# Sixteen of a tile's 88 top-8 removals move from VectorE to ScalarE and GpSimd, and the expert pairs take turns in runs of four rounds

## The chip, the cores and the metric

The kernel runs on one core of one Trainium2 chip. The metric is the device time of one execution in microseconds, as the median of several runs of the same program. The engines are written as in the profile: PE is TensorE's matmuls and PEld its weight loads, DVE is VectorE, ACT is ScalarE, POOL is GpSimd, SP is SyncE, which here only issues DMAs.

## What is computed

A small vision tower: 64 images are cut into 14 x 14 patches and embedded to 197 tokens of 192 numbers, one linear attention layer (no softmax) is added, then one feed-forward layer with 16 experts. The feed-forward layer has nearly all the work. For every token and every expert it sorts the 96 largest of 192 gate features, gathers the token's own values at those places, weights them and runs them through the expert:

```python
pe = softmax(posembed @ pos_w + pos_b, axis=-1)
y = _moe_mlp(hidden_states, sg_w, su_w, sd_w)
for i in range(E):                                   # E = 16
    gate_feature = hidden_states * pe[i] @ gate_w + gate_b   # D = 192
    gate_weight, gate_idx = jax.lax.top_k(gate_feature, K)   # K = 96
    gate_weight = softmax(gate_weight, axis=-1)
    gathered = jnp.take_along_axis(hidden_states, gate_idx, axis=-1)
    y = y + _moe_mlp(gathered * gate_weight, eg_w[i], eu_w[i], ed_w[i])
yn = layernorm(y) * ln_g + ln_b
return silu(yn @ m1_w + m1_b) @ m2_w + m2_b
```

## The kernel before

`phase_a` embeds the first two images. `phase_b` works on tiles of 128 tokens, 99 of them (`TILES`), in a software pipeline: body k sorts tile k on VectorE, gathers for tile k-1 and finishes the experts of tile k-2; while k < 62 it also embeds one more image (`with_image`). Bodies 0 to 2, 61, 62, 99 and 100 are written out; the others stand in two loops of two bodies each (`steps`, L676), with images (3 to 60) and without (63 to 98). Each engine has its own instruction list in program order, and they meet by semaphores only.

**The sort, VectorE.** The 16 experts are eight pairs, each with its 2 x 192 features in `g`. A sort step (`sort_round`, L1494) is one round of one pair: `max` takes the eight largest of each expert (MAX8), `max_index` finds their places (MATCH_VALUE_LOAD and FIND_INDEX8), and `match_replace` (MATCH_VALUE_LOAD and MATCH_REPLACE8) overwrites them with `LOWEST`, so that the next round finds the next eight. There are 12 rounds (`ROUNDS`), and the last needs no removal: 96 steps and 88 removals of a pair per tile. The pairs are sorted one after another, all 12 rounds of one before the next. `start` (L1476) opens a tile: it waits for the end of the last sort and writes `nmax` (L1480), on which ScalarE waits for the start of its next body. VectorE also makes a few reciprocals for the others, at fixed steps: of the softmax sums (`reciprocal_totals`), of the experts' norm (`norm_reciprocal`, `rstd`) and of an image's two norms (`rdev`).

**The gather chain, rounds.** PE, ACT and POOL go through 48 rounds per body (`UNITS`). In round r:
- PE: `broadcast(r)`, two matmuls into `pair`, of which there is one buffer, so it waits for `mark(r-1)`; `candidates(r-1)`, three into `p_cand`; `accumulate(r-3)`, one float32 matmul (two passes) into `acc`, which needs `kept(r-3)`.
- ACT: `mark(r)` (L1187, 128x1024 out of PSUM), `copy_candidates(r-1)` (L1193).
- POOL: `keep(r-1)` (L1392), marks times candidates, in the one of `DEEP` buffers `cand`.

Around these, tables of round numbers place the rest, and `MISC` sets the order in which all of it uses the one PSUM bank `p_misc`:
- `BLOCK_ROUNDS`: 18 expert blocks, mostly in odd rounds: `hidden` and `down` on PE (L989, L1001), Silu and a copy on ACT (`act`, L1291 and L1292), a product on POOL (L1387).
- `X_ROUND` and `GATE_ROUNDS`: the next tile's tokens are transposed (`xt`), and the eight gate products of the next tile are made (L915) and copied into `g` by ACT (`copy_gates`, L1161), each once VectorE has sorted that pair (`s_gf`).
- Indices of a tile are turned into matmul operands in three parts of 512: `float_index` (ACT, L1172), `split_index` (POOL, L1362, L1365, L1367), `cast_index` (ACT, L1179, L1181), then `place_terms` (DMAs from SP). Part c is needed by `broadcast` from round 16c on. Parts 0 and 1 are made in body k itself (floats in rounds 21 and 39, splits 22 and 40, casts 24 and 42), part 2 at the start of the next body (float and split ahead of round 0, cast in round 2).
- In round 2, ACT has the 16 Exp of the softmax (L1284); in rounds 24 and, with an image, 3 and 27 a Sqrt; each change between Silu, Exp and Sqrt is an ACT_TABLE_LOAD.
- `evict` (rounds 19, 35, 48) and `normalise` (11, 13, 15, 17), the four batches of transposed gathered values, and the image's stages (`IMAGE_ROUNDS`).

## Time and profile before

| | |
|---|---|
| median of 3 runs | 17405.56 us (17403.56 to 17408.1) |
| profiled execution | 17402.34 us, its span 17400.5 us |
| PE busy | 15135.9 us (87%), 67368 instructions |
| DVE busy | 16954.1 us (97%), 92582 |
| ACT busy | 11916.2 us (68%), 21908 |
| POOL busy | 9411.8 us (54%), 9182 |
| granted TensorE clock, mean | 0.949 |

Busy time is the union of an engine's instructions, and PE's is pipelined, so its 87% is not 87% of its peak. DVE's groups (MAX8, FIND_INDEX8, MATCH_REPLACE8 and their value loads) overlap each other by a quarter: the time of a step is read from start to start. The waits are listed by the engine that waits and by what ended the wait. An idle time has a price only where the idle engine is the one that the others wait for.

### The profile page before, as it was taken

Reading aid. Unit: us, or ns where it says so; the run is one execution under the profiler, and the core shown is the slowest. Engines: PE = TensorE matmul, PEld = TensorE weight load, DVE = VectorE, ACT = ScalarE, POOL = GpSimd, SP = SyncE. Lnnn points to the kernel's source line nnn. Section 1 sums busy time; section 2 is a strip of 40 time slices with the busy share of each in tenths; the row PEclk is TensorE's granted clock in tenths of the full one; section 3 lists DMA queues with packets and bytes.
Section 4 is the critical chain, followed back from the end, with each engine's and each line's share of the span. In section 5 each row is a group of like instructions: output and inputs, shape, how many; then the busy total and the mean of one; then the engine's idle time right before and its main releaser. Section 6 shows DMA issues by size and latency. Waiting matters only on the chain.

```text
span 17400.5 us, 331481 instructions
## 1 busy us (share of the span) xinstructions
PE 15135.9 (87%) x67368; PEld 8978.9 (52%) x67368; DVE 16954.1 (97%) x92582; ACT 11916.2 (68%) x21908; POOL 9411.8 (54%) x9182
## 2 busy tenths in 40 slices
...
GB/s 42 18 22 19 22 19 22 19 21 19 22 19 21 19 22 19 21 19 21 19 20 20 21 19 20 13 14 14 13 14 15 12 15 12 15 12 15 13 15 11
DMA packets 750830, 317.39 MB, mean 18 GB/s; under 512 B 583923, under 2 KB 663635, under 8 KB 748179
## 3 DMA queue, kind: packets, MB, share of 16 engines
...
## 4 chain that ended last, share of the span: by engine, by line
PE 41%; DVE 39%; ACT 9%; issue 6%; POOL 4%; ACTq 0%; POOLq 0%; DVEq 0%; DMA 0%; another core or an unknown queue 0%
DVE idx L1505 14%; DVE g L1516 13%; PE acc L953 11%; DVE w L1502 11%; PE p_cand L940 7%; PE p_h L989 4%; PE p_y L1001 4%; PE p_misc L915 3%; PE pair L927 3%; PE pair L928 3%; ACT marks L1187 2%; ACT w L1284 2%; PE p_misc L1037 2%; POOL squares L1362 1%; POOL squares L1365 1%
## 5 line engine op out<-in xcount | busy, mean ns | idle before, releaser
L1392 POOL TENSOR_TENSOR cand<-marks,cand 128x512 f32<-128x512 bf16 x4728 | 5483.4, 1162 | 6168.5 <-ACT cand L1193 6162.6
L1505 DVE FIND_INDEX8 idx<-w,g 128x8 uint16<-128x192 f32 x19008 | 6457.3, 352 | 0.0
L1187 ACT ACTIVATE marks<-pair,slot_bias 128x1024 bf16<-128x1024 f32 x4728 | 5248.7, 1110 | 1145.1 <-PE pair L928 1134.3
L1516 DVE MATCH_REPLACE8 g<-w,g 128x192 f32<-128x192 f32 x17424 | 5838.9, 343 | 0.0
L1502 DVE MAX8 w<-g 128x8 f32<-128x192 f32 x19008 | 5790.8, 346 | 0.0
L953 PE MATMUL acc<-cand,gather 128*128 128x512 f32 x9456 | 4898.4, 601 | 588.4 <-ACT gat L1199 303.0
L940 PE MATMUL p_cand<-marks,xbd 128*128 128x512 bf16 x14184 | 3950.1, 388 | 0.0
L1193 ACT ACTIVATE cand<-p_cand 128x512 f32<-128x512 f32 x4728 | 2799.2, 592 | 14.5 <-PE p_cand L940 14.4
L953 PEld LDWEIGHTS acc<-cand,gather 128*128 128x128 f32 x9456 | 1786.8, 193 | 1450.4 <-POOL cand L1392 436.6
L927 PE MATMUL pair<-terms,pick 128*128 128x512 bf16 x4728 | 1859.9, 393 | 630.5 <-ACT marks L1187 522.0
L940 PEld LDWEIGHTS p_cand<-marks,xbd 128*128 128x128 bf16 x14184 | 1407.0, 99 | 1764.6 <-issue 173.1
L915 PE MATMUL p_misc<-gatew,xt 96*128 96x384 f32 (+1 forms) x3196 | 1327.6, 542 | 751.5 <-ACT gwt L1207 694.9
L989 PEld LDWEIGHTS p_h<-gwt,w_gu 96*96 96x96 f32 x12672 | 1557.8, 163 | 802.0 <-issue 793.4
L928 PE MATMUL pair<-terms,pick 128*128 128x512 bf16 x4728 | 1844.5, 390 | 0.0
L989 PE MATMUL p_h<-gwt,w_gu 96*96 96x128 f32 x12672 | 1647.9, 273 | 6.5 <-ACT act L1292 5.1
L1001 PEld LDWEIGHTS p_y<-w_dn,act 96*128 96x128 f32 x6336 | 1124.2, 190 | 763.6 <-issue 732.2
L1387 POOL TENSOR_TENSOR act<-act 96x256 f32<-96x256 f32 x1782 | 1289.7, 724 | 385.7 <-ACT act L1292 385.4
L1291 ACT ACTIVATE act<-p_h 96x256 f32<-96x256 f32 x1782 | 675.6, 379 | 1171.1 <-PE p_h L989 1008.5
L1505 DVE MATCH_VALUE_LOAD idx<-w,g 128x8 f32 x19008 | 1382.6, 73 | 0.0
L1516 DVE MATCH_VALUE_LOAD g<-w,g 128x8 f32 x17424 | 1337.8, 77 | 0.0
L1001 PE MATMUL p_y<-w_dn,act 96*128 96x192 f32 x6336 | 1296.1, 326 | 1.8 <-POOL act L1387 1.8
L915 PEld LDWEIGHTS p_misc<-gatew,xt 96*128 96x128 f32 (+1 forms) x3196 | 638.3, 209 | 1086.0 <-ACT gwt L1207 715.8
...
## 6 DMA issues: line engine op xcount, KB each, us to landing
...
xin<-x_scratch SPq DMA_DIRECT2D x100, 96.0 KB, 1.9
...
```

What stands on the lines that cost most here:

```text
L915: mm = nc.tensor.matmul(p_misc[:, 0:2 * D], xt[0:HALF + f, f, :], gatew[0:HALF + f, f, 2 * q * D:2 * (q + 1) * D], start=f == 0, stop=f == 1)
L927: nc.tensor.matmul(pair[:, 0, :], pick[:, grp, :], terms[c][:, half, 0, :], start=True, stop=True)
L940: mm = nc.tensor.matmul(p_cand[:, u % 2, :], xbd[:, m, u % n].rearrange("p a b -> p (a b)"), marks[u % RING][:, 0, :], start=m == 0, stop= ...
L953: nc.tensor.matmul(acc[:, :], gather[:, first:first + 128], cand[u % DEEP][:], start=grp == 0, stop=grp == last).then_inc(s_acc, 1)
L989: mm = nc.tensor.matmul(p_h[0:HALF, m * 128:(m + 1) * 128], w_gu[:, e, m * HALF:(m + 1) * HALF], gwt[(e // BATCH) % 2][:, e % BATCH, :], s ...
L1001: mm = nc.tensor.matmul(p_y[:, 0:D], act_s[b % 2][:, 0, f * 128:(f + 1) * 128], wd, start=b == 0 and f == 0, stop=b == BLOCKS - 1 and f == 1)
L1187: nc.scalar.activation(marks[u % RING][:], pair[:], ACT.Relu, bias=slot_bias[:], scale=-1.0).then_inc(s_hot, 1)
L1193: nc.scalar.activation(cand[u % DEEP][:], p_cand[:, u % 2, :], ACT.Copy).then_inc(s_cs, 1)
L1392: nc.gpsimd.tensor_tensor(cand[u % DEEP][:], marks[u % RING][:, 1, :], cand[u % DEEP][:], ALU.mult).then_inc(s_kept, 1)
L1502: nc.vector.max(tops[i], feats[i]).then_inc(s_sort, 1)
L1505: op = nc.vector.max_index(idx[:, 2 * pair + i, 8 * r:8 * r + 8], tops[i], feats[i])
L1516: nc.vector.match_replace(feats[i], tops[i], feats[i], LOWEST).then_inc(s_sort, 1)
```

## The change

Of the 11 removals of each pair, those of rounds 3 and 7 (`KILLS`, 16 per tile) are no longer VectorE's:
- VectorE does `max` and `max_index` of such a round and tells `s_offer`. It goes to another pair.
- ACT, `compare(n)`: Sign of (the eighth value minus each feature) for both experts into `below`, and the limit from the eighth's place into `limit`.
- POOL, `remove(n)`: `fate = below + place`, one addition over 128 x 2 x 192.
- ACT, `decide(n)`, one round later: Relu(limit - 2^127 fate), huge where the feature is to go, zero elsewhere; equal values go by place.
- POOL, `apply(n)`: subtracts it from `g` and tells `s_kill`, on which VectorE's next `max` of this pair waits.

So that there is time for this, the pairs take turns (`ORDER`): four of them in runs of four rounds, 0, 1, 2, 3, 0, 1, ..., then 4 to 7. A pair comes back 12 steps after it was left. Kill n of run m stands in rounds 2(m+1)+1 (compare, remove) and the next one (decide, apply).

As four pairs end at about the same time, the rest moves: the gates of pairs 0 to 3 are made in rounds 20, 23, 26 and 28 of the body before, those of pairs 4 to 7 in rounds 3, 4, 6 and 7 of the tile's own body; index part 0 is found after pairs 0 to 2 and made in rounds 25, 26 and 28, parts 1 and 2 both in the next body (floats ahead of round 0 and in round 5, splits 1 and 6, casts 3 and 8). `DEEP` goes from 6 to 4.

```diff
-DEEP = 6
+DEEP = 4
+HUGE = 2.0 ** 127
-X_ROUND, EXP_ROUND, SHARED_ROUND = 5, 2, 18
-GATE_ROUNDS = [8, 14, 20, 26, 32, 38, 44, 3]
+X_ROUND, EXP_ROUND, SHARED_ROUND = 10, 2, 18
+GATE_ROUNDS = [20, 23, 26, 28, 3, 4, 6, 7]
-PART_PAIRS, FOUND_ROUND = [3, 6], 2
-SPLIT_ROUNDS = [22, 40]
-FLOAT_ROUNDS = [21, 39]
-CAST_ROUNDS, LAST_CAST_ROUND = [24, 42], 2
+STREAMS = [[0, 4], [1, 5], [2, 6], [3, 7]]
+RUN = 4
+ORDER = [(pairs[s // ROUNDS], s % ROUNDS + j) for s in range(0, 2 * ROUNDS, RUN) for pairs in STREAMS for j in range(RUN)]
+KILLS = [(pair, r) for pair, r in ORDER if r % RUN == RUN - 1 and r < ROUNDS - 1]
+KILL_ROUNDS = [2 * (ORDER.index(kill) // RUN + 1) + 1 for kill in KILLS]
+LATE_FLOAT_ROUND, LATE_SPLIT_ROUNDS, LATE_CAST_ROUNDS = 5, [1, 6], [3, 8]
+FLOAT_ROUND, SPLIT_ROUND, CAST_ROUND = 25, 26, 28
...
+                def compare(k, parity, n):
+
+                    pair, r = KILLS[n]
+                    act.wait_ge(s_offer, len(KILLS) * k + n + 1)
+                    wait(act, s_lost, len(KILLS) * k + n)
+                    for i in range(2):
+                        nc.scalar.activation(below[:, i, :], g[:, 2 * pair + i, :], ACT.Sign, scale=-1.0,
+                                             bias=w[parity][:, 2 * pair + i, 8 * r + 7:8 * r + 8])
+                    nc.scalar.activation(limit[:], idx[:, 2 * pair:2 * pair + 2, 8 * r + 7], ACT.Identity,
+                                         scale=HUGE / WIDE, bias=half_place[:]).then_inc(s_below, 1)
+
+                def decide(k, n):
+
+                    act.wait_ge(s_fate, len(KILLS) * k + n + 1)
+                    for i in range(2):
+                        op = nc.scalar.activation(fate[:, i, :], fate[:, i, :], ACT.Relu, scale=-HUGE,
+                                                  bias=limit[:, i:i + 1])
+                    op.then_inc(s_lost, 1)
...
+                    def remove(n):
+
+                        wait(pool, s_kill, n)
+                        pool.wait_ge(s_below, len(KILLS) * k + n + 1)
+                        nc.gpsimd.tensor_tensor(fate[:], below[:], place[:].unsqueeze(1).to_broadcast([128, 2, D]),
+                                                ALU.add).then_inc(s_fate, 1)
+
+                    def apply(n):
+
+                        pair, _ = KILLS[n]
+                        both = slice(2 * pair, 2 * pair + 2)
+                        pool.wait_ge(s_lost, len(KILLS) * k + n + 1)
+                        nc.gpsimd.tensor_tensor(g[:, both, :], g[:, both, :], fate[:], ALU.subtract).then_inc(s_kill, 1)
...
+                        if gathers(k) and u in LATE_SPLIT_ROUNDS:
+                            split_index(k - 1, 1 + LATE_SPLIT_ROUNDS.index(u))
+                        if sorts(k) and u == SPLIT_ROUND:
+                            split_index(k, 0)
+                        if sorts(k) and u in KILL_ROUNDS:
+                            remove(KILL_ROUNDS.index(u))
+                        if sorts(k) and u - 1 in KILL_ROUNDS:
+                            apply(KILL_ROUNDS.index(u - 1))
                         if gathers(k):
                             if 1 <= u < PARTS * groups_of(k) + 1:
                                 keep(u - 1)
...
+                        if (pair, r - 1) in KILLS:
+
+                            dve.wait_ge(s_kill, KILLS.index((pair, r - 1)) + 1)
+                        elif r:
+
+                            dve.wait_ge(s_sort, done["replaced", pair, i])
                         nc.vector.max(tops[i], feats[i]).then_inc(s_sort, 1)
...
-                        if r < ROUNDS - 1:
+                        if r < ROUNDS - 1 and (pair, r) not in KILLS:
                             nc.vector.match_replace(feats[i], tops[i], feats[i], LOWEST).then_inc(s_sort, 1)
...
+                            if ORDER[step] == (2, 0):
+
+                                wait(dve, s_flt, PARTS * (k - 1) + 2)
+                                nc.vector.tensor_copy(carrier[:], eps[:])
```

VectorE in the loop without images, steps 2 to 4 of a tile. Before, the removals of the first pair go on:

```order
L1502 MAX w<-g 128x8 x2
L1505 MAX_INDEX idx<-w,g 128x8 x2
L1516 MATCH_REPLACE g<-w,g 128x192 x2
L1502 MAX w<-g 128x8 x2
L1505 MAX_INDEX idx<-w,g 128x8 x2
L1516 MATCH_REPLACE g<-w,g 128x192 x2
```

Changed:

```order
L1576 MAX w<-g 128x8 x2
L1581 MAX_INDEX idx<-w,g 128x8 x2
L1595 MATCH_REPLACE g<-w,g 128x192 x2
L1576 MAX w<-g 128x8 x2
L1581 MAX_INDEX idx<-w,g 128x8 x2
L1576 MAX w<-g 128x8 x2
```

The second step is the fourth round of pair 0; its removal is gone, and the next MAX is that of pair 1.

ScalarE in the loop without images, rounds 3 and 4. `marks` opens a round. Before:

```order
L1187 ACTIVATE marks<-pair,slot_bias 128x1024
L1193 ACTIVATE cand<-p_cand 128x512
L1288 REGISTER_ALU
L138 REGISTER_ALU
L1291 ACT_TABLE_LOAD
L1291 ACTIVATE act<-p_h 96x256
L1292 ACTIVATE act<-p_h 96x256
L1158 ISA
L1161 ACTIVATE g<-p_misc 128x384
L1185 REGISTER_ALU
L1187 ACTIVATE marks<-pair,slot_bias 128x1024
L1193 ACTIVATE cand<-p_cand 128x512
```

Changed, from round 3's `marks` on (ISA rows are waits):

```order
L1232 ACTIVATE marks<-pair,slot_bias 128x1024
L1222 REGISTER_ALU
L1224 ACTIVATE digits<-squares 128x512
L1225 ISA
L1226 ACTIVATE squares<-digits 128x1024
L1238 ACTIVATE cand<-p_cand 128x512
...
L1338 ACT_TABLE_LOAD
L1338 ACTIVATE act<-p_h 96x256
L1339 ACTIVATE act<-p_h 96x256
L1203 ISA
L1206 ACTIVATE below<-g,w 128x192 x2
L1208 ACTIVATE limit<-idx,half_place 128x2
```

The cast has come from round 2 to round 3, and the compare stands behind the expert block. The number of ACT_TABLE_LOADs in the whole list is the same in both kernels, 58.

GpSimd in the loop without images, rounds 5 and 6. Before, a product of act and two of keep:

```order
L1392 TENSOR_TENSOR cand<-marks,cand 128x512
L1385 REGISTER_ALU
L1387 TENSOR_TENSOR act<-act 96x256
L1390 REGISTER_ALU
L1392 TENSOR_TENSOR cand<-marks,cand 128x512
```

Changed:

```order
L1424 TENSOR_TENSOR fate<-below,place 128x384
L1455 REGISTER_ALU
L1457 TENSOR_TENSOR cand<-marks,cand 128x512
L1450 REGISTER_ALU
L1452 TENSOR_TENSOR act<-act 96x256
L1410 REGISTER_ALU
L1413 TENSOR_SCALAR squares<-digits 128x512
L1414 ISA
L1416 TENSOR_SCALAR squares<-squares 128x512
L1417 REGISTER_ALU
L1418 TENSOR_TENSOR digits<-digits,squares 128x512
L1432 TENSOR_TENSOR g<-g,fate 128x384
```

The three steps of a split now stand between the kill's addition and its subtraction, and ahead of the next keep.

## Rows read from the trace of the kernel before

**Rows 1.** The timeline of VectorE, starts of tiles 51, 53, 81, 83: start us, us, engine, line, operation.

```profile
8976.69 0.17 DVE L1480 TENSOR_SCALAR nmax<-w 128x16 f32<-128x16 f32 x1 [2.56 <-remote]
...
9324.93 0.17 DVE L1480 TENSOR_SCALAR nmax<-w 128x16 f32<-128x16 f32 x1 [2.54 <-remote]
...
14160.42 0.17 DVE L1480 TENSOR_SCALAR nmax<-w 128x16 f32<-128x16 f32 x1 [2.43 <-remote]
...
14505.17 0.17 DVE L1480 TENSOR_SCALAR nmax<-w 128x16 f32<-128x16 f32 x1 [2.66 <-remote]
```

**Rows 2.** The chain of work, shares by line: with images, then without.

```profile
by line: PE acc L953 18.9%; PE p_cand L940 11.8%; issue 9.7%; PE p_h L989 6.5%; PE p_y L1001 6.0%; PE p_misc L915 5.4%; PE pair L927 5.0%; PE pair L928 4.5%; ACT marks L1187 3.2%; ACT w L1284 3.0%; PE p_misc L1037 2.7%; POOL squares L1362 2
...
by line: DVE idx L1505 36.3%; DVE g L1516 33.5%; DVE w L1502 28.7%; issue 1.0%; DVE rtotal L1487 0.1%; DVE carrier L1527 0.1%; DVE nmax L1480 0.0%; DVE rstd_b L1491 0.0%; DVE carrier L1535 0.0%; DVEq L686 0.0%; DVEq L1534 0.0%; DVEq L138 0.
```

**Rows 3.** The waits in 12000 to 17000 us: total us, times, longest.

```profile
ACT digits L1172 <- DVE nmax L1480: 231.9, 29, 9.6
PE p_misc L1009 <- POOL yn L1452: 136.9, 29, 5.1
```

**Rows 4.** The timeline of VectorE, one sort step and the next one's start.

```profile
8702.22 0.60 DVE L1502 MAX8 w<-g 128x8 f32<-128x192 f32 x2
...
8703.40 0.06 DVE L1516 MATCH_VALUE_LOAD g<-w,g 128x8 f32 x1
...
8704.05 0.34 DVE L1502 MAX8 w<-g 128x8 f32<-128x192 f32 x1
```

**Rows 5.** Groups by line: count, busy us, mean ns of one, idle before. ScalarE.

```profile
L1224 ACT ACTIVATE x_i<-h_i,nmu_i 99x192 f32<-99x192 f32 x124 | 55.7, 449 | 0.5 <-POOL nmu_i L1398 0.5
...
L1231 ACT ACTIVATE dev_i<-ssq_i,eps_i 99x2 f32<-99x2 f32 x124 | 36.7, 296 | 1.5
...
L1179 ACT ACTIVATE digits<-squares 128x512 bf16<-128x512 f32 x297 | 187.5, 631 | 8.1 <-POOL digits L1367 8.0
...
L1181 ACT ACTIVATE squares<-digits 128x1024 bf16<-128x1024 bf16 x297 | 313.9, 1057 | 9.4
```

**Rows 6.** The timeline of ScalarE: two instructions back to back.

```profile
9029.59 0.37 ACT L1292 ACTIVATE act<-p_h 96x256 f32<-96x256 f32 x1
9029.85 1.11 ACT L1187 ACTIVATE marks<-pair,slot_bias 128x1024 bf16<-128x1024 f32 x1
```

**Rows 7.** Windows: rounds 3-8, 9-18, 19-26, 27-30, 31-44 of tile 51, with images.

```profile
core 0: us, PE busy (x) PEld busy (x) DVE busy (x) ACT busy (x) POOL busy (x), PEclk, DMA share, GB/s
9001.60:9021.20 19.60, 19.19 (x73) 10.58 (x74) 19.60 (x109) 16.46 (x27) 10.08 (x11) 0.86 0.00 1
9021.20:9054.00 32.80, 32.80 (x158) 20.53 (x157) 32.80 (x180) 21.56 (x39) 18.15 (x19) 1.00 0.00 1
9054.00:9085.90 31.90, 27.98 (x132) 17.18 (x131) 31.06 (x170) 22.99 (x45) 17.28 (x17) 1.00 0.08 17
9085.90:9097.70 11.80, 10.88 (x54) 6.45 (x53) 10.22 (x57) 11.01 (x19) 5.61 (x8) 1.00 0.01 2
9097.70:9141.60 43.90, 40.63 (x179) 23.12 (x178) 43.90 (x242) 29.71 (x47) 31.84 (x33) 1.00 0.16 41
```

**Rows 8.** Groups by line, GpSimd.

```profile
L1392 POOL TENSOR_TENSOR cand<-marks,cand 128x512 f32<-128x512 bf16 x4728 | 5483.4, 1162 | 6168.5 <-ACT cand L1193 6162.6
...
L1387 POOL TENSOR_TENSOR act<-act 96x256 f32<-96x256 f32 x1782 | 1289.7, 724 | 385.7 <-ACT act L1292 385.4
...
L1362 POOL TENSOR_SCALAR squares<-digits 128x512 f32<-128x512 bf16 x297 | 574.9, 1936 | 432.2 <-ACT digits L1172 413.3
...
L1373 POOL TENSOR_TENSOR w<-w,rtotal 128x384 f32<-128x384 f32 x396 | 326.6, 825 | 0.0
```

**Rows 9.** Window: rounds 3 to 5 of tile 83, without images.

```profile
14522.00:14531.50 9.50, 9.30 (x32) 4.82 (x33) 9.50 (x53) 7.94 (x14) 4.26 (x5) 0.76 0.01 3
```

**Rows 10.** Windows: two sort steps each, GpSimd nearly idle, then busy.

```profile
8986.23:8989.89 3.66, 3.45 (x20) 1.79 (x19) 3.66 (x21) 2.46 (x7) 0.36 (x3) 1.00 0.12 8
9071.60:9075.26 3.66, 2.65 (x13) 2.03 (x13) 3.66 (x21) 1.72 (x4) 3.66 (x4) 1.00 0.00 0
```

More of the change, by code:

```diff
@@ L118, in exists @@
         return True
-    if name == "gate" and q == GATES - 1:
+    if name == "gate" and q >= EARLY_GATES:
         return 1 <= k < TILES
@@ L568, in phase_b @@
         gat = sb("gat", [128, WIDE])
+        below = sb("below", [128, 2, D], BF16)
+        fate = sb("fate", [128, 2, D])
+        place = sb("place", [128, D])
+        limit = sb("limit", [128, 2])
+        half_place = sb("half_place", [128, 1])
         act_s = [sb(f"act{b}", [HALF, 2, 2 * 128]) for b in range(2)]
@@ L1158, in copy_gates @@
                     act.wait_ge(s_gp, gate_count(k, q))
[L1159 to L1160 removed]
+                    if q < EARLY_GATES:
+                        wait(act, s_gf, EARLY_GATES * k + q + 1)
                     nc.scalar.activation(g[:, 2 * q:2 * q + 2, :].rearrange("p a b -> p (a b)"),
```

87 lines of the change are left out of this document (54 added, 33 removed).

## The prediction

> **What bounds the kernel now.** I read the starts of VectorE's tiles first. The L1480 instruction opens a tile on VectorE, and two bodies make one turn of the loop, so the third start minus the first gives two tiles: 9324.93 - 8976.69 = 348.2 us while images are still being embedded, 14505.17 - 14160.42 = 344.8 us later [rows 1]. Both loops have an idle 2.4 to 2.7 us in front of every second L1480: it belongs to the turn of the loop, and stays.
>
> Those two numbers are close, but they have different owners. The chain of work in the stretch with images runs through TensorE (acc, p_cand, p_h and so on); in the stretch without images it is VectorE's three sort lines, 36.3 + 33.5 + 28.7 = 98.5% [rows 2]. The waits of the late stretch agree: ScalarE waits 231.9 / 29 = 8.0 us a tile for VectorE's next tile to begin (nmax), TensorE 136.9 / 29 = 4.7 for a row that VectorE's rstd released late [rows 3]. Without these 12.7 us the gather chain there would take 159.7. So 61 tiles with images (1 to 61) go at the pace of the gather chain, TensorE and ScalarE passing work to each other 48 times a tile, 174.1 us each; about 37 tiles after them go at VectorE's pace, 172.4 us each. The change makes VectorE's work shorter and ScalarE's and GpSimd's longer. It must be priced in each of the two stretches by itself.
>
> **VectorE: what leaves.** One sort step (two experts, one round of eight) is 8704.05 - 8702.22 = 1.83 us from MAX8 to MAX8, and its removal part runs from 8703.40 to 8704.05, 0.65 us [rows 4]. Sixteen of them leave: 16 x 0.655 = 10.5 us per tile. A tile of VectorE without waits and without the turn is 344.8 - 2.6 = 342.2, halved 171.1, so 160.6 is left, 161.9 with half a turn. If nothing else moved, the 37 late tiles would give 37 x 10.5 = 389 us, and the tiles with images nothing.
>
> **ScalarE: what is added.** Per kill there are two Sign over 128x192 with a bias from memory, one Identity over 128x2, and one round later two Relu over 128x192. None of these is in the trace of before. The nearest rows are x_i, Square over 99x192 with such a bias, 0.449, and dev_i over 99x2, 0.296 [rows 5]. Instructions back to back overlap: an act copy of 96x256 takes 0.37, but the next instruction starts 0.26 after it [rows 6], so 0.1 less for each. Compare is 0.35 + 0.35 + 0.2 = 0.9, decide 0.7, together 1.6 us; bounds are 1.2 (0.25 apiece, as that act copy, for all but the Identity) and 2.1 (no overlap). Times 16 this is 25.6 us per tile on ScalarE. In the gather chain it is hidden only where ScalarE would have idled.
>
> **The chain with images, stretch by stretch** (tile 51, by the busy times of its rounds) [rows 7]. A cast costs 0.63 + 1.06 less overlap, 1.6, and a float, as wide as the cast's first half, 0.5 [rows 5]. A gate copy is 0.4 on ScalarE and its matmuls 1.3 on TensorE (two of 0.55 and their loads), estimates from the same rounds.
> - Rounds 3 to 8: 19.6 us long, ScalarE busy 16.5. Added are three kills (4.8), two casts (3.2), a float (0.5), the gates of rounds 4, 6, 7 (1.2), less the gate of 8 and xt (0.8): 25.4. ScalarE becomes the bound. On top comes GpSimd: its split now stands in round 6, ahead of the subtraction and of keep(5). Its first step takes 1.94, the second is as wide, the third, 512 wide like keep, 1.16, with some 0.3 between 5.3 us, then come 0.85 and keep's 1.16 [rows 8]; accumulate(5), due in round 8, and the cast of round 8 wait for it, 1.6 us. 27.0, so **+7.4**, and -1.6 in round 2, which the cast leaves.
> - Rounds 9 to 18: 32.8 long, TensorE full, ScalarE 21.6. Five kills add 8.0: 29.6, under TensorE's 31.5 once the gate of 14 has left. Hidden, **-0.5**.
> - Rounds 19 to 26: 31.9. The cast of 24 leaves a place where ScalarE works alone (-1.9), a gate comes at 23 (+0.9), the float moves to 25 (+0.5): **-0.5**.
> - Rounds 27 to 30: 11.8 long and ScalarE busy 11.0 of it. Two kills, a cast, a gate: 16.2, **+4.4**. Nothing hides this.
> - Rounds 31 to 44: 43.9 long; ScalarE 29.7, GpSimd 31.8, TensorE 40.6. Three gates leave TensorE (36.7), cast, float and gates leave ScalarE and six kills come (36.0), split leaves GpSimd and twelve operations come (37). All three stand near 36.5; they don't interlock perfectly, so I take 41, **-2.9**.
> The sum is -1.6 + 7.4 - 0.5 - 0.5 + 4.4 - 2.9 = **+6.3 us** per tile with images. With every stall hidden and 1.2 for a kill it is about +1.5; with 2.1 and no slack found in the last stretch about +9. VectorE, 171 us with its waits for the first kills, is not the bound there.
>
> **GpSimd.** Each kill has two additions over 384 elements; L1373 has this shape and takes 0.825 [rows 8], 32 x 0.83 = 26 us per tile. GpSimd is busy 31.8 of 43.9 us where it is fullest [rows 7]; by its sum it is no bound.
>
> **The late tiles.** VectorE comes back to a pair 12 steps after it left it. The second kill is the tight one. Its step is 20: 20 x 1.83 - 5 x 0.655 = 33.3 us after the tile's start. The chain: mark of round 3 of tile 83 stands at 14522.0 - 14505.2 = 16.8 [rows 1, 9], less the cast of round 2, 15.2; rounds 3 to 5 are 9.5 us long with ScalarE busy 8.0, and get a cast 1.6, two compares 1.8, a decide 0.7, a gate and a float less xt 0.5: 12.6, with a little waiting 12.8, and the compare is done at 28.0. GpSimd then adds (0.85), keeps (1.16), multiplies act (0.72), splits (5.3) and only then subtracts (0.85): 8.9, done at 36.9. VectorE waits some 3.4 us, and the tile becomes 160.6 + 3.4 + 1.3 = 165.3: **-7.1 us**. Bounds: no wait at all, -10.5; four more us of delay, -3. The gather chain of such a tile, 159.7 without its waits, gets the same edits (+5.5 in rounds 3 to 8, -1.6, -0.5, -0.5, +1.8 in 27 to 30, where its ScalarE has more slack, -2.9), about 161.5, so it stays behind VectorE, barely.
>
> Other edits cost nothing: DEEP 4 suffices since accumulate(r-4) stands ahead of candidates(r-1) on TensorE; the early gates wait for pairs that are sorted a round or more before; on the queue of SyncE the later casts of parts 1 and 2 hold xsh and h1t, needed from round 18 on; cover there is ten rounds.
>
> **A port rule against the change.** VectorE's two windows of 3.66 us hold 21 instructions each and are full, once with GpSimd busy 0.36 and once 3.66 [rows 10]: GpSimd's additions cost VectorE nothing. The Trainium skill (Perfetto Trace Analysis, "Optimizing Scalar/DVE Operations") warns that GpSimd and VectorE share a read port, so that moving work between them might not help. By these rows it doesn't bite.
>
> **The sum**, on the profiled run of 17402.3 (3.2 under the median, span 17400.5): first tile -10; 61 x 6.3 = +384; 36 x -7.1 = -256; last sort tile -7; the tail, with the late parts, +3. 17402 - 10 + 384 - 256 - 7 + 3 = 17516; I say **17510**.
>
> **The rivals.**
> - *ScalarE's work hides* (other side: faster). The chain absorbs the kills in rounds 3 to 8 and 27 to 30 because rounds further on catch up, +1.5 per tile: 17402 + 92 - 270 = 17224. For it: in the five stretches ScalarE idles 38.2 of 140 us. Against: in both stretches the idle is 3.1 and 0.8 us. It decides below +3.9 per tile; at +4.4 the two stretches cancel. 30%.
> - *The late tiles turn chain-bound too.* If their gather chain needs 169 instead of 161.5, they win 3.4 and not 7.1: 17516 + 37 x 3.7 = 17653. For it: there are 4 us between the two. 8%.
> - *GpSimd's extra work blocks VectorE* by a shared port: 32 x 0.83 = 26 us per tile, 2600 in all, about 20000. Against it are the two windows. 1%. The port rule above would be its cause.
> - *No kill saves anything*, since VectorE waits for each as long as the removal took: late tiles 172.4, 17760. Only the second kill has less than 2 us of slack. 2%.
>
> **How the numbers follow.** My forecast (between +5 and +9 per tile with images, late tiles -4 to -10) has 45%, and the band between it and the first rival (+3.9 to +5) 14%. A change within 0.2%, 35 us, can't be told from none, and this band is about that. Faster by more: the first rival, 0.30; within: 0.14; slower: 0.45 + 0.08 + 0.01 + 0.02 = 0.56. The range takes in the first rival's middle and the second: 17200 to 17700.
>
> **What would show it.** In the new profile two tiles with images take about 361 us and two late ones about 330.6; VectorE shows waits in the image part of 15 to 20 us a tile for g from GpSimd at the second kill, and about 3 in the late part; ScalarE's busy time rises by some 2500 us, GpSimd's by 2600; rounds 3 to 8 stretch to 27 us and 27 to 30 to 16. I am wrong if two image tiles stay under 354, or if a Relu or Sign over 192 elements takes well under 0.4.

## The result and the profile after

The changed kernel takes 17942.27 us (median of 4 runs, 17933.56 to 17951.02), the kernel before 17405.03 beside it: a ratio of 1.0308 with a 95% interval of 1.0291 to 1.0326. I had forecast 17510 with a range up to 17700. The direction was right; the loss is five times the one forecast and outside the range.

The profiled execution has a span of 17936.9 us. The first two sections of its page, without the slices:

```profile
span 17936.9 us, 339511 instructions
## 1 busy us (share of the span) xinstructions
PE 15566.4 (87%) x66133; PEld 9027.7 (50%) x67356; DVE 15990.9 (89%) x86346; ACT 14262.9 (80%) x29825; POOL 12240.2 (68%) x12350
```

VectorE has 963 us less to do than before (16954.1), ScalarE 2347 more, GpSimd 2828 more, and the kernel is 537 us longer: VectorE now stands idle for 1946 us where it was idle for 446. The starts of the tiles of [rows 1] in the timeline of VectorE:

```profile
9614.47 0.17 DVE L1550 TENSOR_SCALAR nmax<-w 128x16 f32<-128x16 f32 x1 [2.51 <-remote]
...
9990.10 0.17 DVE L1550 TENSOR_SCALAR nmax<-w 128x16 f32<-128x16 f32 x1 [2.62 <-remote]
...
14814.51 0.17 DVE L1550 TENSOR_SCALAR nmax<-w 128x16 f32<-128x16 f32 x1 [2.83 <-remote]
...
15145.97 0.17 DVE L1550 TENSOR_SCALAR nmax<-w 128x16 f32<-128x16 f32 x1 [3.18 <-remote]
```

Two tiles with images take 375.6 us instead of 348.2, two late ones 331.5 instead of 344.8. The late tiles do what was forecast (330.6). The whole miss is in the tiles with images. The waits of that stretch (3000 to 10000 us, 37.4 tiles; total us, times, longest) name the place:

```profile
DVE w L1576 <- POOL g L1432: 819.9, 246, 11.2
...
PE acc L979 <- POOL cand L1457: 329.4, 188, 3.8
```

and the same line in the late stretch (12000 to 17000, 30 tiles):

```profile
DVE w L1576 <- POOL g L1432: 92.0, 37, 3.9
```

So VectorE waits 22 us in a tile with an image, and 3.1 in a late one, for GpSimd to subtract the fates from `g`. The others don't wait for VectorE: in 3000 to 10000 us no listed wait of ScalarE, TensorE or GpSimd was ended by it. The chain of work (3000 to 10000) has GpSimd's split in it with 3.1% for each of its first two steps (in [rows 2] the first of them is the last entry, at 2 and some percent); the line is cut as the view cuts it:

```profile
by line: issue 23.7%; PE acc L979 13.1%; PE p_cand L966 7.3%; POOL cand L1457 6.5%; PE p_y L1027 4.3%; PE p_h L1015 4.2%; ACT marks L1232 3.8%; PE p_misc L1063 3.1%; POOL squares L1413 3.1%; POOL squares L1416 3.1%; PE pair L954 2.9%; PE pa
```

A quarter of its "issue" are stretches of 11.5 us, one a tile, at the end of which GpSimd gets what ScalarE's first compare writes (`limit`); ScalarE works through them, so this share is ScalarE's.

The windows of the same stretches of tile 51 as in [rows 7] (rounds 3 to 8, 9 to 18, 19 to 26, 27 to 30, 31 to 44; columns as there):

```profile
9642.30:9673.40 31.10, 25.35 (x77) 13.04 (x79) 11.92 (x64) 25.61 (x47) 18.34 (x19) 0.79 0.15 36
9673.40:9706.50 33.10, 32.90 (x154) 19.68 (x155) 33.10 (x181) 28.48 (x63) 25.88 (x28) 0.99 0.02 7
9706.50:9737.10 30.60, 28.46 (x132) 18.05 (x135) 30.56 (x169) 21.96 (x44) 16.58 (x18) 1.00 0.00 1
9737.10:9752.90 15.80, 12.10 (x55) 7.00 (x55) 11.59 (x62) 15.71 (x31) 12.05 (x12) 0.98 0.15 35
9752.90:9795.20 42.30, 38.76 (x164) 21.07 (x166) 38.80 (x210) 35.38 (x72) 38.06 (x44) 0.97 0.13 32
```

In rounds 3 to 8 no engine is full: of 31.1 us TensorE works 25.4, VectorE 11.9, ScalarE 25.6 (before 16.5), GpSimd 18.3. To compare kernels I take, from each trace, the distance between the `marks` that open the rounds, as a mean over tiles 8 to 57 (with images):

| us per tile with an image | rounds 45 to 2 | 3-8 | 9-18 | 19-26 | 27-30 | 31-44 | tile |
|---|---|---|---|---|---|---|---|
| before | 34.1 | 19.6 | 32.8 | 31.9 | 11.8 | 43.9 | 174.1 |
| forecast, difference | -1.6 | +7.4 | -0.5 | -0.5 | +4.4 | -2.9 | +6.3 |
| changed | 34.7 | 30.7 | 33.4 | 30.6 | 15.9 | 42.1 | 187.3 |
| measured difference | +0.5 | +11.2 | +0.6 | -1.3 | +4.1 | -1.8 | +13.2 |

(Rounds 45 to 47 and 0 to 2 stand together, since time moves between the end of one body and the start of the next when the two engines change places in waiting.) Within these stretches three rounds stand out: round 8 rises from 3.8 to 7.8 us and round 0 from 6.3 to 8.5, and round 2, which the cast has left, falls from 11.6 to 10.0. What rounds 6 to 8 look like on GpSimd, in the timeline of tile 51:

```profile
9659.49 0.92 POOL L1424 TENSOR_TENSOR fate<-below,place 128x384 f32<-128x384 bf16 x1 [4.66 <-ACT limit L1208]
9660.36 1.16 POOL L1457 TENSOR_TENSOR cand<-marks,cand 128x512 f32<-128x512 bf16 x1
9661.49 0.72 POOL L1452 TENSOR_TENSOR act<-act 96x256 f32<-96x256 f32 x1
9662.29 1.93 POOL L1413 TENSOR_SCALAR squares<-digits 128x512 f32<-128x512 bf16 x1
9664.41 1.94 POOL L1416 TENSOR_SCALAR squares<-squares 128x512 f32<-128x512 f32 x1 [0.19 <-POOL squares L1413]
9666.43 1.16 POOL L1418 TENSOR_TENSOR digits<-digits,squares 128x512 bf16<-128x512 bf16 x1
9667.55 0.99 POOL L1432 TENSOR_TENSOR g<-g,fate 128x384 f32<-128x384 f32 x1
9668.50 1.16 POOL L1457 TENSOR_TENSOR cand<-marks,cand 128x512 f32<-128x512 bf16 x1
```

The split takes the 5.3 us of the forecast. Behind it stand the subtraction, for which VectorE waits, then `keep`, then a step of the image (`x_i`), then the `fate` of the next removal. TensorE and ScalarE in round 8 of the same tile, which opens at 9666.4:

```profile
9669.72 1.52 PE L979 MATMUL acc<-cand,gather 128*128 128x512 f32 x2 [2.79 <-POOL cand L1457]
...
9671.56 0.80 ACT L1215 ACTIVATE fate<-fate,limit 128x192 f32<-128x192 f32 x2 [1.73 <-POOL fate L1424]
9673.41 1.11 ACT L1232 ACTIVATE marks<-pair,slot_bias 128x1024 bf16<-128x1024 f32 x1 [1.05 <-PE pair L954]
```

So the split holds up the rounds in two places, TensorE's `acc` at `keep` and ScalarE's `decide` at `fate`.

### The profile page after: what moved, and what is told of

Same layout as the page of the kernel before. It is cut to its first block, busy times and chain, and to the rows that moved or that the text cites. A ratio compares the mean times of both kernels' runs of the same rounds, so it can differ in the third digit from the quotient of the medians.

```text
span 17936.9 us, 339511 instructions
## 1 busy us (share of the span) xinstructions
PE 15566.4 (87%) x66133; PEld 9027.7 (50%) x67356; DVE 15990.9 (89%) x86346; ACT 14262.9 (80%) x29825; POOL 12240.2 (68%) x12350
## 4 chain that ended last, share of the span: by engine, by line
PE 34%; issue 21%; DVE 17%; POOL 16%; ACT 10%; POOLq 1%; ACTq 0%; DVEq 0%; DMA 0%; another core or an unknown queue 0%
PE acc L979 10%; DVE idx L1581 7%; POOL cand L1457 6%; PE p_cand L966 6%; DVE w L1576 5%; DVE g L1595 5%; PE p_h L1015 3%; PE p_y L1027 3%; ACT marks L1232 3%; POOL squares L1413 3%; POOL squares L1416 3%; PE pair L954 2%; PE p_misc L1063 2%; PE pair L953 2%; POOL g L1432 2%
## 5 line engine op out<-in xcount | busy, mean ns | idle before, releaser
L1576 DVE MAX8 w<-g 128x8 f32<-128x192 f32 x19008 | 5769.4, 344 | 1445.6 <-POOL g L1432 1439.9
L979 PE MATMUL acc<-cand,gather 128*128 128x512 f32 x9456 | 5105.9, 624 | 1072.7 <-POOL cand L1457 739.0
L1595 DVE MATCH_REPLACE8 g<-w,g 128x192 f32<-128x192 f32 x14256 | 4762.7, 341 | 0.0
L966 PE MATMUL p_cand<-marks,xbd 128*128 128x512 bf16 x13882 | 3936.2, 390 | 15.7 <-issue 0.7
L1424 POOL TENSOR_TENSOR fate<-below,place 128x384 f32<-128x384 bf16 x1584 | 1453.0, 917 | 2780.8 <-ACT limit L1208 2765.7
L979 PEld LDWEIGHTS acc<-cand,gather 128*128 128x128 f32 x9456 | 1739.8, 196 | 2165.6 <-POOL cand L1457 1051.8
L1015 PEld LDWEIGHTS p_h<-gwt,w_gu 96*96 96x96 f32 x12672 | 1625.1, 169 | 870.4 <-issue 861.8
L953 PE MATMUL pair<-terms,pick 128*128 128x512 bf16 x3809 | 1510.3, 397 | 516.5 <-ACT marks L1232 400.9
L954 PE MATMUL pair<-terms,pick 128*128 128x512 bf16 x4726 | 1854.2, 392 | 83.1 <-ACT marks L1232 13.6
L1015 PE MATMUL p_h<-gwt,w_gu 96*96 96x128 f32 x12672 | 1705.3, 279 | 6.5 <-ACT act L1339 5.1
L1432 POOL TENSOR_TENSOR g<-g,fate 128x384 f32<-128x384 f32 x1584 | 1578.1, 996 | 148.5 <-ACT fate L1215 130.4
L1215 ACT ACTIVATE fate<-fate,limit 128x192 f32<-128x192 f32 x3168 | 1265.2, 453 | 185.6 <-POOL fate L1424 183.4
L1581 DVE MATCH_VALUE_LOAD idx<-w,g 128x8 f32 x19008 | 1345.4, 71 | 0.0
```

Source lines behind the costliest of these rows:

```text
L953: nc.tensor.matmul(pair[:, 0, :], pick[:, grp, :], terms[c][:, half, 0, :], start=True, stop=True)
L954: nc.tensor.matmul(pair[:, 1, :], pick[:, grp, :], terms[c][:, half, 1, :], start=True, stop=True)\
L966: mm = nc.tensor.matmul(p_cand[:, u % 2, :], xbd[:, m, u % n].rearrange("p a b -> p (a b)"), marks[u % RING][:, 0, :], start=m == 0, stop= ...
L979: nc.tensor.matmul(acc[:, :], gather[:, first:first + 128], cand[u % DEEP][:], start=grp == 0, stop=grp == last).then_inc(s_acc, 1)
L1015: mm = nc.tensor.matmul(p_h[0:HALF, m * 128:(m + 1) * 128], w_gu[:, e, m * HALF:(m + 1) * HALF], gwt[(e // BATCH) % 2][:, e % BATCH, :], s ...
L1432: nc.gpsimd.tensor_tensor(g[:, both, :], g[:, both, :], fate[:], ALU.subtract).then_inc(s_kill, 1)
```

## The experiments

Four theories were at stake. A: the removals cost the tiles with images their time. B: the moved gate writes and index work do. C: of the removals' cost, much is GpSimd's split between their two halves. D: much is ScalarE's own time. Each kernel below starts from the changed one.

**The turns without the removals, and the removals in late tiles alone.**

```diff
-KILLS = [... if r % RUN == RUN - 1 and r < ROUNDS - 1]
+KILLS = [... if r % RUN == RUN - 1 and r < ROUNDS - 1 and False]
```

> All that the change moves, with none of its 16 removals taken off VectorE: pairs in runs of four rounds, four gate writes in rounds 3, 4, 6 and 7, the last third's index work in rounds 5 to 8. Theory A (the removals done by ScalarE and GpSimd cost the image tiles their 13.2 us): image tiles within 3 us of the kernel before, late tiles at 172 us, total 17400 to 17600. Theory B (the moved gate writes and index work cost them, the removals little): image tiles keep 9 us or more of the 13.2 while the late tiles lose their 7 us gain, total 18000 to 18250.

Measured: 17335.22 us, ratio 0.996 (0.9945 to 0.9974). The total is somewhat under the range of theory A. Tiles with images take 172.7 us, late ones 172.5. Theory B falls: without removals, all the moved gates and index work cost nothing, they even gain 1.4 us. Its chain is VectorE's in tiles with images too, which it was not in [rows 2]:

```profile
by line: DVE idx L1581 31.6%; DVE g L1595 29.4%; DVE w L1576 25.2%; PE acc L979 2.5%; issue 2.0%; PE p_cand L966 1.7%; PE p_h L1015 0.8%; PE p_y L1027 0.7%; PE pair L953 0.6%; PE pair L954 0.6%; PE p_misc L941 0.6%; PE p_misc L1063 0.4%; AC
```

The second kernel writes, for every removal (`compare`, `decide`, `remove`, `apply`, and the skipped `match_replace`):

```diff
-                            if r in KILL_ROUNDS:
+                            if active(k) and r in KILL_ROUNDS:
```

with `active(k)` true where there is no image, and the counts of its semaphores taken from tile 62 on.

> The removals leave VectorE only in the 37 tiles without an image; the order of rounds and gate writes is that of the change everywhere. Theory A: image tiles as in the kernel with turns alone, late tiles 165 us, total 17150 to 17350, faster than before. Theory B: image tiles at 184 to 187 us, total 17850 to 17950, as the changed kernel.

Measured: 17079.41 us, ratio 0.9814 (0.9797 to 0.983), again a little under theory A's range. Tiles with images 172.6, late ones 165.5. It beats both kernels. The 16 removals cost a tile with an image 187.3 - 172.7 = 14.6 us, and give a late one 7.

**Where the split stands.**

```diff
-LATE_FLOAT_ROUND, LATE_SPLIT_ROUNDS, LATE_CAST_ROUNDS = 5, [1, 6], [3, 8]
+LATE = 5, [1, 6], [3, 8]
+LATER = 18, [1, 19], [3, 21]
```

(`LATE` stays for the last tile; `place_terms(k - 1, 2)` moves behind the load of `h1t`.)

> The change with the index work of the last third (float, split, cast and its loads) at rounds 18, 19 and 21 instead of 5, 6 and 8. Theory C (GpSimd's split of 5.3 us in round 6 delays keep, compare and decide behind it, and is what makes round 8 cost 7.8 us instead of 3.8): rounds 3 to 8 of an image tile lose about 4 of their 11.2 us excess and give back 1 at rounds 18 to 21, total 17700 to 17780. If the split lies beside other waits: 17900 to 17990.

Measured: 17498.05 us, ratio 1.0056 (1.0039 to 1.0073), so 444 us under the changed kernel, more than theory C expected. Rounds 3 to 8 fall from 30.7 to 24.9 us, rounds 19 to 26 rise from 30.6 to 32.1, and the tile falls from 187.3 to 181.5. The edit moves the float and the cast too, so not all of it is the split's: of the 5.8 us in rounds 3 to 8, 2.3 are work that leaves ScalarE there (busy 25.4, now 23.1), and the other 3.5 are time in which ScalarE did nothing (5.3 us, now 1.8). Round 8 alone falls from 7.8 to 2.5 us. The same place on GpSimd, tile 51:

```profile
9362.05 0.92 POOL L1433 TENSOR_TENSOR fate<-below,place 128x384 f32<-128x384 bf16 x1 [3.53 <-ACT limit L1217]
9362.93 1.16 POOL L1466 TENSOR_TENSOR cand<-marks,cand 128x512 f32<-128x512 bf16 x1
9364.05 0.72 POOL L1461 TENSOR_TENSOR act<-act 96x256 f32<-96x256 f32 x1
9364.74 0.99 POOL L1441 TENSOR_TENSOR g<-g,fate 128x384 f32<-128x384 f32 x1
```

From the start of `fate` to the start of the subtraction it is 2.7 us here and 8.1 in the changed kernel. VectorE's wait at the second removal falls from a mean of 7.4 us to 1.3; that at the first stays at 8.3. The late tiles gain as well, 165.5 to 163.1. A further 1.4 us of the tile come from round 31 (5.5 us, now 4.0), from which nothing was moved. Its windows in tile 51, changed kernel first, differ in the granted clock, 0.76 and 1.00:

```profile
9752.90:9758.60 5.70, 5.70 (x27) 3.69 (x26) 4.90 (x27) 3.66 (x11) 3.52 (x6) 0.76 0.01 1
9452.40:9456.30 3.90, 3.90 (x26) 2.85 (x25) 3.11 (x17) 3.47 (x10) 3.42 (x6) 1.00 0.00 0
```

Why the clock there rises when the split leaves round 6 was not tried. VectorE's wait in the whole stretch, with the line that takes the place of L1576:

```profile
DVE w L1585 <- POOL g L1441: 552.2, 253, 11.2
```

**Eight removals instead of sixteen**, with the split in round 6 and in round 19.

```diff
-KILLS = [... if r % RUN == RUN - 1 and r < ROUNDS - 1]
+KILLS = [... if r % RUN == RUN - 1 and r < ROUNDS - 1 and r == 7]
```

> The change with 8 removals moved instead of 16: of each pair's seven that are not its last only that of round 7 (each pair gives one, at the end of its second run), so none falls in rounds 3 to 10 of a tile. Theory A (a removal is dear where it meets the gate writes and ScalarE's image work of rounds 3 to 8): rounds 3 to 8 return to within 4 us of before, late tiles gain about 3.5 us instead of 7, total 17350 to 17550. Theory B (gate writes and index work): rounds 3 to 8 keep 9 of their 11.2 us, total 18000 or more.

> Eight removals (round 7 of each pair) with the split at round 19; with it in round 6 the total was 17329 and image tiles took 176.5 us. If the split costs only where removals are due in rounds 3 to 8 (theory C as it stands now): no change within 30 us, 17300 to 17350. If the split in round 6 costs an image tile whenever removals hold VectorE back at all: 17150 to 17250.

Measured: 17329.19 us (0.9954, 0.9938 to 0.9971) and 17358.43 us (0.9975, 0.9966 to 0.9984). Tiles with images take 176.5 and 176.6 us, late ones 167.2 both times, which is 172.5 less the whole 8 x 0.66 us of the removals, more than the 3.5 us expected. Without a removal in rounds 3 to 10, the split in round 6 costs a tile no more than the split in round 19. Eight removals still cost a tile with an image 3.8 us, all of it outside rounds 3 to 8. And VectorE's first wait doesn't go with the early removals, it moves to the first one that is left:

```profile
DVE w L1576 <- POOL g L1432: 294.0, 59, 11.8
```

**The work of the two engines.** In the first kernel Sign and Relu take 2 columns of each expert, in the second GpSimd's two operations do. Both leave out the removal of the other 190 columns, so their results are wrong and only their time counts.

```diff
-nc.scalar.activation(below[:, i, :], g[:, 2 * pair + i, :], ACT.Sign, ...
+nc.scalar.activation(below[:, i, 0:2], g[:, 2 * pair + i, 0:2], ACT.Sign, ...
...
-nc.gpsimd.tensor_tensor(g[:, both, :], g[:, both, :], fate[:], ALU.subtract)
+nc.gpsimd.tensor_tensor(g[:, both, 0:2], g[:, both, 0:2], fate[:, :, 0:2], ALU.subtract)
```

> The changed kernel with ScalarE's Sign and Relu on 2 columns instead of 192 (the output is no longer the reference's), every wait kept. Theory D (ScalarE's own time, about 0.65 us of each Relu and Sign pair, some 16 removals a tile, is what image tiles pay): image tiles lose 5 us or more, total 17550 to 17650. Theory C (the removal is slow because GpSimd's two steps stand behind its split and keeps): image tiles lose under 2.5 us, total 17750 to 17900.

> The changed kernel with GpSimd's two steps of a removal on 2 columns instead of 192, Relu reading the signs (the output is no longer the reference's), every wait kept, the split still in round 6. Theory C: GpSimd's 1.9 us a removal and what queues behind them go, image tiles lose 6 us or more, total 17400 to 17550. Theory D: they lose under 3 us, total 17750 to 17900.

> All 16 removals with the split moved to round 19 (17498 us), ScalarE's and GpSimd's parts of every removal on 2 columns instead of 192 (the output is no longer the reference's), every wait kept. If the image tile pays for work (theory G): ScalarE's part alone gave 6.0 us a tile, GpSimd's adds 1 to 3 here, so image tiles at 172 to 175 us and late tiles at VectorE's own 162.5, total 16900 to 17100. If it pays for the order and the handovers: image tiles at 178 us or more, total above 17270.

Measured: ScalarE's part small, 17513.59 us (1.0063, 1.0047 to 1.0078), tiles with images 181.3; GpSimd's part small, 17545.24 (1.0083, 1.0067 to 1.0098), 182.3; both, with the split at round 19, 17093.11 (0.9819, 0.9804 to 0.9834), 175.7. The first two did not tell C from D as I had put them, since each is partly right: ScalarE's time gives 6.0 us a tile, GpSimd's 5.0, each with the split still in round 6. The third tells more. It is 5.7 us a tile under the kernel with the split moved, and its tile is just above the 172 to 175 us that theory G (the chain of the rounds is what takes the time) named. What is left above the 172.6 of the kernels without removals here is 3.1 us: the removals still cost something at 2 columns. Groups of this kernel, by line (count, busy us, mean ns):

```profile
L1226 ACT ACTIVATE fate<-fate,limit 128x2 f32<-128x2 f32 x3168 | 760.4, 294 | 17.5 <-POOL fate L1435 17.5
...
L1443 POOL TENSOR_TENSOR g<-g,fate 128x4 f32<-128x4 f32 x1584 | 319.1, 201 | 479.2 <-ACT fate L1226 476.4
```

and of the changed kernel:

```profile
L1215 ACT ACTIVATE fate<-fate,limit 128x192 f32<-128x192 f32 x3168 | 1265.2, 453 | 185.6 <-POOL fate L1424 183.4
...
L1206 ACT ACTIVATE below<-g,w 128x192 bf16<-128x192 f32 x3168 | 1255.8, 448 | 30.0 <-DVE idx L1581 29.6
...
L1432 POOL TENSOR_TENSOR g<-g,fate 128x384 f32<-128x384 f32 x1584 | 1578.1, 996 | 148.5 <-ACT fate L1215 130.4
```

A Relu falls only from 453 to 294 ns. The Trainium skill (ScalarE: Activation LUTs, "What ACT_TABLE_LOAD costs") gives such an ACTIVATE, with its bias from memory, 280 ns and 0.833 per column: 440 and 282. The rows agree within 13 ns. By the two rows, a Relu over 192 columns spends nearly two thirds of its 453 ns whatever its width.

**Comparing earlier.** In a tile with an image, with the split moved, the first removal is offered 24 us before ScalarE comes to compare it, and VectorE waits for it. If only the compare's place is at fault (theory F, against G: the chain of the rounds is what takes the time), it helps to move it. So I moved it and all after it two rounds, and in a second kernel (`2 * (...) + 2`) one round, earlier.

```diff
-KILL_ROUNDS = [2 * (ORDER.index(kill) // RUN + 1) + 1 for kill in KILLS]
+KILL_ROUNDS = [2 * (ORDER.index(kill) // RUN) + 1 for kill in KILLS]
```

> All 16 removals, the last third's index work at rounds 18 to 21, and each removal compared by ScalarE two rounds earlier than in the change (rounds 1, 3, 5, ... instead of 3, 5, 7, ...). With the index work moved alone, VectorE waits 8.3 us at the first removal of an image tile (and 14.4 us over the tile), while the same removal had been offered 24 us before ScalarE's compare. Theory F (the wait is the place in ScalarE's order, rounds behind VectorE in an image tile): VectorE's wait falls from 14.4 to under 4 us, image tiles from 181.5 to 170 to 173 us, total 16800 to 17000. Theory G (ScalarE's and TensorE's chain is what an image tile with removals takes, and VectorE's wait only shows it): the wait turns up at other steps, image tiles stay at 179 us or more, total 17350 to 17500.

> As the kernel with both moves, but each removal one round earlier only (rounds 2, 4, 6, ...). Theory F: the first wait (8.3 us) shrinks by about the time of one round there, to 0 to 4 us, total between 16800 and 17300, no better than two rounds earlier. Theory G: 17350 to 17500.

> The same two rounds earlier with the split left in round 6 as in the change. Theory F: most of VectorE's 22.2 us of waits in an image tile go, image tiles at 173 to 178 us, total 16950 to 17300. Theory G: 17800 or more. Against the kernel with both moves it gives what the split in round 6 costs once removals are not due: under 2 us a tile by F (6 us in the order of the change).

Measured: 17882.51 us (1.0273, 1.0256 to 1.029), 17445.71 (1.0022, 1.0012 to 1.0032) and, with the split left in round 6, 18393.37 (1.057, 1.0553 to 1.0588). Tiles with images take 184.6, 181.0 and 190.6 us against 181.5 with the split moved alone. The first is slower than either theory expected; the second and the third lie where G had put them. In the kernel with both moves VectorE's wait at the first removal falls from 8.3 to 1.2 us and all its waits for `g` from 14.4 to 8.2 (theory F had said under 4), but more than that turns up at its reciprocals, which are the next things that it needs from the chain of the rounds. One round earlier, the first wait stays at 8.2. So theory F falls: with the first wait all but gone, the tile is no shorter. In the kernel with both moves (3000 to 10000 us, 38 tiles):

```profile
DVE w L1585 <- POOL g L1441: 313.3, 244, 3.9
...
DVE rstd_b L1570 <- ACT sd_b L1383: 232.5, 38, 6.2
DVE rtotal L1566 <- ACT w L1340: 147.3, 38, 8.5
```

That tiles got longer shows the split's trap a second time. Rounds 27 to 30 take 19.7 us in tiles with images, 3.9 more than with the split moved alone; by subtraction, an estimate, the tile would stand at 180.8 without them, near the 181.5 of the split moved alone and the 181.0 of one round earlier. Two rounds earlier, the ninth removal has its halves in rounds 25 and 26, and the split of part 0 stands in 26. GpSimd in a late tile of that kernel:

```profile
15147.89 0.92 POOL L1433 TENSOR_TENSOR fate<-below,place 128x384 f32<-128x384 bf16 x1 [5.23 <-ACT limit L1217]
...
15150.69 1.94 POOL L1422 TENSOR_SCALAR squares<-digits 128x512 f32<-128x512 bf16 x1
15152.82 1.94 POOL L1425 TENSOR_SCALAR squares<-squares 128x512 f32<-128x512 f32 x1 [0.19 <-POOL squares L1422]
15154.84 1.16 POOL L1427 TENSOR_TENSOR digits<-digits,squares 128x512 bf16<-128x512 bf16 x1
15155.95 0.99 POOL L1441 TENSOR_TENSOR g<-g,fate 128x384 f32<-128x384 f32 x1
```

Rounds 27 to 30 of its late tiles take 20.9 us instead of 14.8, and the late tile 169.0 instead of 163.1. One round earlier the same split stands directly ahead of the ninth removal and not between its halves, and rounds 27 to 30 take 16.6 us with images and 15.7 late: 0.7 and 0.9 more, not 3.9 and 6.1. This is the nearest that these kernels come to telling "between the halves" from "beside a removal". With the split left in round 6 it stands between the halves of the third removal; VectorE waits 7.0 us there and not 1.3, and the tile is 190.6 instead of 184.6. Theory F had these 6.0 us at under 2.

**TensorE's clock.** In rounds 3 and 4 of tile 51 the granted clock is 0.50 to 0.70 after idle stretches of 2.7 to 3 us, and four gate matmuls take 2.4 and 2.9 us instead of 1.5:

```profile
9642.48 2.44 PE L941 MATMUL p_misc<-gatew,xt 96*128 96x384 f32 x4 [2.96 <-ACT gwt L1252]
...
9650.39 2.93 PE L941 MATMUL p_misc<-gatew,xt 96*128 96x384 f32 x4 [2.73 <-ACT g L1187]
...
9660.28 1.46 PE L941 MATMUL p_misc<-gatew,xt 96*128 96x384 f32 x4
```

```diff
+                        if gathers(k) and with_image(k) and r in range(0, 9):
+                            for _ in range(3):
+                                nc.tensor.matmul(p_h[HALF:128, 0:512], pick[:, 0, 0:32], pick[:, 0:4, :]..., start=True, stop=True)
```

> The changed kernel with three idle matmuls of 512 columns (0.21 us each at the full clock) ahead of TensorE's work in each of rounds 0 to 8 of an image tile, into a corner that nothing reads. Theory E (the granted clock of 0.50 in rounds 0 and 3 to 4, which makes four gate matmuls take 2.9 us and not 1.5, comes from TensorE's idle time there and costs the tile several us): the granted clock of rounds 0 to 8 rises and the total falls by 100 us or more, to 17650 to 17850. If the low clock lies beside the wait for the removal: 17930 to 18150, since the idle matmuls add up to 5.8 us a tile.

> Removals in tiles without an image only and the last third's index work late (16982 us), with three idle matmuls ahead of TensorE's work in rounds 0 to 8 of image tiles. If TensorE's low clock there bounds image tiles without removals: 16850 to 16930. If VectorE, which never waits for a removal there, bounds them: 16970 to 17000, no change.

Measured: on the changed kernel 17799.79 us (1.0224, 1.0208 to 1.024), 142 under it, and tiles with images at 185.1; on the best kernel 17073.13 (0.981, 0.9794 to 0.9827), 91 above it. The window of rounds 3 to 8 of tile 51 with the idle matmuls:

```profile
9531.30:9560.10 28.80, 26.46 (x93) 12.18 (x95) 12.50 (x70) 25.47 (x48) 17.25 (x17) 0.90 0.10 22
```

The clock is 0.90 there instead of 0.79, and the stretch 2.3 us shorter. So theory E is right in kind and small in size: the tile gives back 2.2 of the 13.2 us. This is not the clock's share alone: what the idle matmuls cost is in it, a gap of TensorE that goes with them too (the last section), and round 31, where there are none, still takes 5.0 us. On the best kernel, where VectorE sets the pace, they only cost: 1.5 us a tile, where I had expected no change.

**The best kernel, and room in tiles with images.** The removals in late tiles only, with the split at round 19:

> Removals leave VectorE in the 37 tiles without an image only, and the index work of the last third stands at rounds 18, 19 and 21. If the two gains add up (the removals' split stall is there in late tiles too, 165.5 to 163.1 us, and tiles without removals don't mind where the split is): 17079 less 37 times 2.4, so 16990, within 30 us. If the split costs image tiles nothing in round 6 but something in round 19: 17000 to 17100. If it costs them in round 6 even without removals: 16850 to 16950.

Measured: 16982.07 us, ratio 0.9757 (0.9744 to 0.9771), tiles at 172.6 and 163.1 us: the two gains add up. It is 2.4% faster than the kernel before. Then with the last four (and in a second kernel, `KILLS[14:16]`, the last two) removals in tiles with images as well:

```diff
+IMAGE_KILLS = KILLS[12:16]
+def kills_of(k):
+    return IMAGE_KILLS if with_image(k) else KILLS
```

> Removals of tiles without an image as in the change, in image tiles only the last four (compared in rounds 35 to 41), index work of the last third late. VectorE's work in an image tile falls by 4 times 0.6 us. If the rounds have room for ScalarE's 1.6 us each there: image tiles 172.6 to 170.2, total 16982 less 146, so 16830 to 16870. If the chain of the rounds is at its limit in an image tile (by G): image tiles at 173 to 176, total 17000 to 17190.

> As the kernel with the last four, but the last two only (rounds 39 and 41). With room: image tiles at 171.4, total 16900 to 16920. Without: 16980 to 17080.

Measured: 17034.33 us (0.9789, 0.9776 to 0.9803) and 17006.65 (0.9773, 0.9758 to 0.9788), tiles with images 173.9 and 173.2 us. Rounds 45 to 47 take 18.8 us in the best kernel and 14.1 in the changed one, and I had read the difference as room. It isn't there: with two removals that stretch falls to 14.2 us, rounds 0 to 2 rise from 16.1 to 20.4, and rounds 31 to 44, where the removals stand, from 38.0 to 39.4. The chain of the rounds was waiting for VectorE at one edge of the body and making it up at the other. Even two removals lengthen a tile that has no room for them.

## Why the forecast missed

The forecast has one number for tiles with images, +6.3 us; it is +13.2, and 61 times 6.9 us is 421 of the 426 us between the sum (17516) and the median. By its steps:

- **VectorE, what leaves:** right. 16 removals were to take 10.5 us; its busy time in a late tile falls from 170.8 to 160.8 us.
- **ScalarE, what is added:** 1.6 us for a removal was too much by a little: (148.4 - 124.7) / 16 = 1.48 us in tiles with images. GpSimd's 0.83 for an addition was too little, 0.92 and 1.00.
- **Rounds 3 to 8, +7.4: the step that failed.** ScalarE's sum was right (25.4 us forecast, 25.4 busy as the mean of the 50 tiles). The term that failed is the delay by GpSimd's split, 1.6 us: the stretch is 30.7 us long, so ScalarE stands still for 5.3. I had counted one `accumulate` and one cast behind the split, and neither the subtraction in the same queue nor the next `fate`, for which ScalarE's `decide` waits. With the split, the float and the cast moved away, these 5.3 us fall to 1.8. The missing 3.7 us are over half of the 6.9.
- **Round 0, for which the forecast has nothing: +2.2.** Round 2 fell by the 1.6 us forecast, but round 0 rose from 6.3 to 8.5, so rounds 45 to 2 show +0.5 and not -1.6. With the idle matmuls round 0 takes 6.9, though rounds 45 to 47 then take 0.9 more; the last section has what happens in round 0.
- **VectorE "is not the bound there":** this held in the changed kernel. No other engine's listed wait is ended by VectorE in 3000 to 10000 us, and shortening its wait at the first removal shortened no tile. Its 22.8 us of added idle time, against 9.5 us less work, are what the longer chain looks like from VectorE. How close the two stood is what the forecast left out: VectorE was busy for 171.2 of 174.1 us before, and the kernel with the turns alone is VectorE's to 86%. With the removals the chain alone is the longer one, and the work taken off VectorE buys nothing.
- **Rounds 9 to 18, "hidden", -0.5:** +0.6. Against the kernel with the turns alone, five removals cost 1.5 us there. Rounds 31 to 44, -2.9: -1.8; round 31 alone rose by 1.7 (3.8 us to 5.5), and 1.4 of that go where its granted clock is up. ScalarE's idle time hid most of these removals, not all.
- **Rounds 27 to 30, +4.4:** +4.1. ScalarE is busy for 15.7 of 15.8 us, as forecast (16.2).
- **The late tiles, 165.3 us:** 165.5. Right, and by its steps: the second compare is done 27.9 us after the tile's start (forecast 28.0), the subtraction at 37.0 (36.9), and VectorE waits 2.9 us for it (3.4), as means of tiles 67 to 94.
- **The signs:** the waits for `g` in tiles with images are 22 us, above the 15 to 20 named, and not at the second removal alone: 8.4 us at the first, 7.4 at the second. ScalarE's and GpSimd's busy times rose by 2347 and 2828 us (2500 and 2600 forecast).
- **Rivals.** *ScalarE's work hides* fell. That late tiles turn chain-bound and that no removal saves anything fell with the 165.5 us of the late tiles. That a shared port blocks VectorE fell too: MAX8 takes 344 ns on average with GpSimd busy for 12240 us, and took 346 with 9412.

The 14.6 us that removals cost a tile with an image, in parts that experiments took away one after the other: 5.9 with the index work moved off the removals (187.3 to 181.5), 1.4 of it in round 31; 5.7 with the two engines' time per column (to 175.7); and 3.1 that stay at 2 columns, where ScalarE is still busy for 138.3 - 124.9 = 13.4 us more a tile. In another order the parts would differ: ScalarE's columns gave 6.0 and GpSimd's 5.0 with the split in place. The last part I did not split between the price per instruction and the handovers. Of the whole, 2.2 us go with the idle matmuls that hold TensorE's clock up in rounds 0 to 8.

## What to carry to other kernels

When work moves from a full engine to others with idle time, ask in each stage whether the full engine is alone at its limit there. Where it is (late tiles), the move pays; where a chain of the other engines is as long (174 against 171 us), the time saved is not collected and what the chain can't hide is lost, so do it in the first stage only. When an operation is cut in two halves with another engine between them, look up what stands between the halves in the queue of each engine: a split of 5.3 us there, with the work around it, cost 5.9 us per tile, and nothing measurable where no removal had its halves around it. And idle time at the edge of a pipelined body is no room until a kernel has used it.

## What the runs showed of the chip

The embedding's matmuls had a gap without a releaser, in bodies that open a turn of the loop, which the kernel before does not have. TensorE in tile 51 of the changed kernel:

```profile
9618.33 0.65 PE L1063 MATMUL p_misc<-wlin_b,patches_b 128*99 128x192 f32 x3
9621.01 3.04 PE L1063 MATMUL p_misc<-wlin_b,patches_b 128*99 128x192 f32 x9 [2.03 <-issue]
9623.98 0.96 PE L1064 MATMUL p_misc<-row_base,row_kind 2*99 2x192 f32 x2
9624.87 4.16 PE L1063 MATMUL p_misc<-wlin_b,patches_b 128*98 128x192 f32 x12
```

After these 2.03 us, on top of the gap at the turn itself, the granted clock is at 0.50 and twelve matmuls take 4.16 us; before the change they took 2.19. With 27 idle matmuls in the body the same twelve take 2.19 again, and the gap is gone from this place. It is there with the turns alone too, where it costs nothing, as VectorE sets the pace. What makes it was not tried.
